# Normalising one tile of each batch on VectorE instead of ScalarE in three of four layer norms

## The chip, the cores and the metric

The kernel runs on one core of a Trainium2 chip. The metric is the device time of one execution in microseconds. Engines are named as in the profile: PE is TensorE (PEld its weight loads), DVE VectorE, ACT ScalarE, POOL GpSimd, SP SyncE, which here only issues DMAs.

## What is computed

Two transformer layers on x of shape (4, 256, 256) in float32; each layer adds a gated cross-attention or a gated linear stage and a gated mixture of experts, each behind a layer norm:

```python
def _layernorm(x, axis=-1, eps=1e-05):
    m = jnp.mean(x, axis=axis, keepdims=True)
    v = jnp.var(x, axis=axis, keepdims=True)
    return (x - m) / jnp.sqrt(v + eps)

x = x + jnp.tanh(g_xattn[0]) * _L0_xattn_ref(_layernorm(x), ...)   # 8-bit quantised linear stage
x = x + jnp.tanh(g_ffn[0]) * _L0_ffn_ref(_layernorm(x), ...)       # 8 experts, 2 chosen, and shared ones
x = x + jnp.tanh(g_xattn[1]) * _L1_xattn_ref(_layernorm(x), ...)   # attention
x = x + jnp.tanh(g_ffn[1]) * _L1_ffn_ref(_layernorm(x), ...)       # 32 experts, 4 chosen, and a shared one
```

The four layer norms are called layer norm 0 to 3 here. The change touches 1, 2 and 3.

## The kernel before

The 1024 tokens lie in eight tiles of 128 tokens (one per partition) by 256 features; two tiles make a batch, and a layer norm goes batch by batch (b = 0 to 3). `xr` holds the residual, `ln` the normalised rows, `lnT` the same transposed. Each engine has one instruction stream written out by hand, in the order of the program; semaphores are the only order between engines, and an engine's instructions start in the order written.

In one layer norm the engines hand a batch on like this:

- VectorE (`layer_norm`, L717): in step b it first updates the residual of batch b (`update`: in layer norm 1 the quantised stage's result, L877 and L884; in 2 the experts' results, L1138; in 3 the attention's result, `add_attended`, L1210, which waits for TensorE). It takes statistics of both tiles (`bn_stats` L741, `bn_aggr` L751) and writes the variance (L758), which releases GpSimd. Between these stand the small steps of the batch before: two Newton steps (L725, L746, L754) on GpSimd's root, and `nmr`, the negative mean times the reciprocal root (L761), which releases ScalarE through `norm_ready`. There is a fifth step, b = 4, for the last batch's small steps alone; it has no update.
- GpSimd (`norm_roots`, L448, the power at L446): one starting root of 128x2 per batch.
- ScalarE (`normalise`, L506): two activations per batch, one per tile, `ln = xr * rstd + nmr` with a scale and a bias per partition. In `normalise_and_turn` (L562) the copy of the batch before from PSUM to `lnT` (L569) stands behind them.
- TensorE (`turned`, L1361): waits for the batch's statistics, runs a few matmuls of zeros (`keep_busy`, L1354, counts in `WARM`), waits for both normalised tiles, transposes them (`turn_ln`, L1256), and runs the stage that uses the batch before: `router` (L1374) in layer norms 1 and 3, `attend` (L1382) in 2. Its results go back to VectorE in layer norm 3.
- SP (`rows_out`, L409): in layer norms 1 and 3 it stores each batch of `ln` to DRAM, from where GpSimd gathers rows by expert (`packed_rows`, L458). In layer norm 1 the first part of layer 1's weights is loaded by the same queue, ahead of these stores.

Layer norm 0 feeds the first stage in the same way and keeps both tiles on ScalarE. After layer norm 1 come the choice of experts and FFN 0; layer norm 2, the attention product and layer norm 3 follow one another directly; then the choice of experts and FFN 1.

Of the kernel before, what the change touches and what calls it, by code (L numbers as in the profile page):

```python
# [6 lines left out]
ALU = mybir.AluOpType  # L7
# [8 lines left out]
B, S, D = 4, 256, 256  # L16
NT = B * S // P
TPB = S // P
# [71 lines left out]
def program(nc, x, fside, ctxt, g_x, g_f, rw0, gu0, dn0a, dn0b, wqk, bqk, rw1, ebias, w1, consts, out):  # L90
    with ExitStack() as ctx:
        def sb(name, shape, dt=F32):
            return ctx.enter_context(nc.sbuf_tensor(name, shape, dt))

        def sem(name):
            return ctx.enter_context(nc.semaphore(name))
# [20 lines left out]
        xr = sb("xr", [P, NT, D])  # L117
        ln = sb("ln", [P, NT, D])
# [25 lines left out]
        rstd = sb("rstd", [P, NT])  # L144
        nmr = sb("nmr", [P, NT])
# [134 lines left out]
        rstd_ready = sem("rstd_ready")  # L280
        norm_ready = sem("norm_ready")
        normed = sem("normed")
        erec_ready = sem("erec_ready")
        fsT_ready = sem("fsT_ready")
        cxT_ready = sem("cxT_ready")
# [86 lines left out]
        def X_DONE(f, routed):  # L372

            return NT * (1 + 3 * f + routed)
# [16 lines left out]
        @block.sync  # L391
        def _(sp):
            for b in range(B):
                sp.dma_start(xr[:, TPB * b:TPB * b + TPB, :],
                             x[b].rearrange("(t p) d -> p t d", p=P)).then_inc(in_x[b], 16)
            sp.dma_start(fs, fside.rearrange("b (t p) d -> p b t d", p=P)).then_inc(in_fs, 16)
            sp.dma_start(gate[:, 0:2], g_x.partition_broadcast(P)).then_inc(in_small, 16)
            sp.dma_start(gate[:, 2:4], g_f.partition_broadcast(P)).then_inc(in_small, 16)
            sp.dma_start(eb_sb[:], ebias.partition_broadcast(P)).then_inc(in_small, 16)
            sp.dma_start(rw_sb[0][:], rw0).then_inc(in_small, 16)  # L400
            sp.dma_start(rw_sb[1][:], rw1).then_inc(in_small, 16)

            sp.wait_ge(in_fs, 16)
            sp.wait_ge(in_small, 16 * SMALL)
            sp.dma_start(gu0_sb, gu0).then_inc(in_g0, 16)
            sp.dma_start(dn0a_sb, dn0a).then_inc(in_g0, 16)
            sp.dma_start(dn0b_sb, dn0b).then_inc(in_g0, 16)

            def rows_out(f):  # L409

                by_token = ln_rows[f].rearrange("(t p) d -> p t d", p=P)
                for b in range(B):
                    sp.wait_ge(normed, NT * (1 + 2 * f) + TPB * (b + 1))
                    sp.dma_start(by_token[:, TPB * b:TPB * b + TPB, :],
                                 ln[:, TPB * b:TPB * b + TPB, :]).then_inc(ln_out[f], 16)

            def results_in(F):
                f = F.f
                by_token = results[f].rearrange("(t p k) d -> p t (k d)", k=F.chosen, p=P)
                sp.wait_ge(y_out[f], 16 * F.packed)  # L420
                for t in range(NT):
                    sp.dma_start(yk[f][:, t, :, :].rearrange("p k d -> p (k d)"), by_token[:, t]).then_inc(in_yk[f][t], 16)  # L422

            sp.wait_ge(x_done, NT)
            sp.wait_ge(attT_ready, B)
            sp.dma_start(w1_sb[:, LATE * W1:], w1[:, LATE * W1:]).then_inc(in_w1, 16)
            rows_out(0)
            results_in(F0)

            sp.wait_ge(t_y_psum[0], F0.pairs + NT)  # L430
            sp.dma_start(w1_sb[:, 0:LATE * W1], w1[:, 0:LATE * W1]).then_inc(in_w1, 16)
            rows_out(1)
            results_in(F1)
            by_tile = out.rearrange("b (t p) d -> p (b t) d", p=P)
            for t in range(NT):
                sp.wait_ge(x_done, X_DONE(1, 0) + t + 1)
                sp.dma_start(by_tile[:, t, :], xr[:, t, :]).then_inc(out_done, 16)
            sp.wait_ge(out_done, 16 * NT)
# [51 lines left out]
        def _(act):  # L490
# [14 lines left out]

            def normalise(layer, b):  # L506
                act.wait_ge(norm_ready, layer * B + b + 1)
                for t in range(TPB * b, TPB * b + TPB):
                    nc.scalar.activation(ln[:, t, :], xr[:, t, :], ACT.Identity, bias=nmr[:, t:t + 1],  # L509
                                         scale=rstd[:, t:t + 1]).then_inc(normed, 1)  # L510

# [177 lines left out]
        def _(dve):  # L689
            chain = [0]  # L690

            def tick(ins):

                chain[0] += 1
                ins.then_inc(dve_chain, 1)
                return chain[0]
# [17 lines left out]
            def tiles_of(b):  # L714
                return slice(TPB * b, TPB * b + TPB)

            def layer_norm(layer, update=None):  # L717


                def newton_starts(b):  # L720

                    last = tiles_of(b - 1)
                    dve.wait_ge(stats_ready, layer * B + b)
                    dve.wait_ge(rstd_ready, layer * B + b)
                    return tick(nc.vector.tensor_tensor(nw[:, 0, last], var[:, last], rstd0[:, last], ALU.mult))  # L725

                for b in range(B + 1):
                    now, last = tiles_of(b), tiles_of(b - 1)
                    tiles = range(NT)[now]
                    if b < B and update:  # L730
                        update(b)
                    if b >= 1 and layer:
                        vr = newton_starts(b)
                    if b < B:
                        if layer:

                            dve.wait_ge(x_done, NT * (layer - 1 if layer == 1 else layer) + TPB * (b + 1))
                        else:
                            dve.wait_ge(in_x[b], 16)
                        for t in tiles:  # L740
                            summed = tick(nc.vector.bn_stats(stats[:, t, :], xr[:, t, :]))  # L741
                    if b >= 1 and not layer:
                        vr = newton_starts(b)
                    if b >= 1:
                        dve.wait_ge(dve_chain, vr)
                        vrr = tick(nc.vector.scalar_tensor_tensor(nw[:, 1, last], nw[:, 0, last], -0.5, rstd0[:, last],  # L746
                                                                  ALU.mult, ALU.mult))
                    if b < B:
                        dve.wait_ge(dve_chain, summed)
                        for t in tiles:  # L750
                            joined = tick(nc.vector.bn_aggr(mv[:, t, :], stats[:, t, :]))  # L751
                    if b >= 1:
                        dve.wait_ge(dve_chain, vrr)
                        root = tick(nc.vector.scalar_tensor_tensor(rstd[:, last], nw[:, 1, last], 1.5, rstd0[:, last],  # L754
                                                                   ALU.add, ALU.mult))
                    if b < B:
                        dve.wait_ge(dve_chain, joined)
                        nc.vector.tensor_scalar(var[:, now], mv[:, now, 1], LN_EPS, None, ALU.add).then_inc(stats_ready, 1)  # L758
                    if b >= 1:
                        dve.wait_ge(dve_chain, root)  # L760
                        nc.vector.scalar_tensor_tensor(nmr[:, last], mv[:, last, 0], -1.0, rstd[:, last], ALU.mult,  # L761
                                                       ALU.mult).then_inc(norm_ready, 1)


            def col_max(dst, src):
# [483 lines left out]
        def _(pe):  # L1249
# [6 lines left out]
            def turn_ln(b, done):  # L1256
                for c in range(DC):
                    for t in range(TPB):
                        ins = turn(bank[b][:, S * c + P * t:S * c + P * t + P], ln[:, TPB * b + t, P * c:P * c + P], ident)
                ins.then_inc(done, 1)  # L1260
# [93 lines left out]
            def keep_busy(n):  # L1354


                zb = zero[:].bitcast(BF16)
                for _ in range(n):
                    mm(bank[5][:], zb[:, 0:P], zb)

            def turned(layer, use):  # L1361

                for b in range(B + 1):
                    if b < B:

                        pe.wait_ge(stats_ready, layer * B + b + 1)
                        keep_busy(WARM[layer][b])
                        pe.wait_ge(normed, NT * layer + TPB * (b + 1))
                        turn_ln(b, lnT_psum)
                    if b >= 1:  # L1370
                        pe.wait_ge(lnT_ready, B * (layer - 1) + b)
                        use(b - 1)
# [300 lines left out]
```

## Time and profile before

| | us |
|---|---|
| median of 3 runs | 357.52 (356.7 to 358.58) |
| the profiled execution | 357.29 |
| its span | 355.5 |
| TensorE busy | 301.4 (85%) |
| VectorE busy | 238.3 (67%) |
| ScalarE busy | 177.0 (50%) |
| GpSimd busy | 110.2 (31%) |

Busy time is counted over the whole span, and the stages have different limits; the expert loops of FFN 0 and FFN 1 take most of it. The layer norms lie at about 64 to 78 us (layer norm 1) and 175 to 202 us (layer norms 2 and 3). Times in rows count from the start of the span.

### The profile page before, as it was taken

How to read it: one execution, taken by the hardware profiler on the slowest of the kernel's cores; microseconds unless marked ns; L12 is line 12 of the kernel's file. 1: busy time of each engine (PE TensorE's matmuls, PEld its weight loads, DVE VectorE, ACT ScalarE, POOL GpSimd, SP SyncE). 2: the span in 40 equal slices, each digit the busy share in tenths (PEclk: the TensorE clock that was granted, in tenths of full speed). 3: DMA queues.
4: the chain of work that ended last, by engine and by line, in shares of the span. 5: the costliest groups of instructions: out<-in, count | busy, mean ns of one | idle time of the engine just before them, and what ended most of it. 6: DMA issues, size and time to landing. Idle time of an engine off the chain costs nothing.

```text
span 355.5 us, 6101 instructions
## 1 busy us (share of the span) xinstructions
PE 301.4 (85%) x1572; PEld 237.6 (67%) x1577; DVE 238.3 (67%) x813; ACT 177.0 (50%) x532; POOL 110.2 (31%) x123
## 2 busy tenths in 40 slices
PE   2993857697999999999679707899999999999996
PEld 1782636476876777778447505478888877877874
DVE  4889669948462333444798378458888887767756
ACT  3666647473345455443226820157677557775310
POOL 1110030200235324445033000575554046665500
PEclk9997657999999999999989958699999999999999
DMA  8892000099312111111995200232222012222296
GB/s 249 257 417 107 0 0 2 1 376 378 131 52 75 56 46 44 61 62 69 326 442 213 90 0 0 60 106 84 80 81 70 0 47 89 90 89 76 89 354 237
DMA packets 15312, 44.51 MB, mean 125 GB/s; under 512 B 3120, under 2 KB 9520, under 8 KB 14640
## 3 DMA queue, kind: packets, MB, share of 16 engines
q1 hardware_dynamic: 9200, 30.67, 22.7%
q0 software_dynamic: 4608, 12.59, 11.2%
q10 hardware_dynamic: 1472, 0.87, 1.0%
q8 instruction: 15, 0.25, 0.3%
q14 instruction: 17, 0.14, 0.1%
HBM read 34.68 MB, written 9.44 MB: 124 GB/s over the span
## 4 chain that ended last, share of the span: by engine, by line
PE 68%; DVE 19%; DMA 5%; issue 3%; ACT 2%; SPq 1%; POOL 1%; DVEq 0%; ACTq 0%; POOLq 0%
PE bank L1254 54%; PE bank L1251 11%; DMA space<-results 3%; PE bank L1459 2%; DVE amq L766 2%; DMA space<-in_ctxt 2%; DVE stats L741 2%; DVE xr L1138 1%; DVE space L810 1%; DVE space L817 1%; DVE space L859 1%; SPq L422 1%; DVE topi L905 1%; DVE space L877 1%; DMA results<-space,result_i 1%
## 5 line engine op out<-in xcount | busy, mean ns | idle before, releaser
L1254 PE MATMUL bank<-space 128*128 (+5 forms) x666 | 163.7, 385 | 3.8 <-DVE space L963 1.7
L1254 PEld LDWEIGHTS bank<-space 128*128 128x128 f32 (+2 forms) x666 | 112.5, 185 | 28.3 <-issue 4.4
L466 POOL DMA_INDIRECT space<-ln_rows,token_i x48 | 45.8, 954 | 84.7 <-PE bank L1251 33.7
L1096 DVE SCALAR_TENSOR_TENSOR space<-space,keep,bank 128x256 f32 x86 | 41.3, 480 | 40.7 <-PE bank L1254 24.8
L1251 PE MATMUL bank<-cst,space 128*128 128x128 f32 (+1 forms) x285 | 55.5, 286 | 13.2 <-DMA space<-in_ctxt 7.1
L473 POOL DMA_INDIRECT results<-space,result_i x48 | 46.8, 975 | 55.0 <-DVE space L1096 54.4
L1251 PEld LDWEIGHTS bank<-cst,space 128*128 128x128 f32 (+1 forms) x285 | 38.3, 146 | 27.3 <-issue 11.1
L622 ACT ACTIVATE space<-space 128x128 f32<-128x128 f32 x71 | 22.1, 311 | 40.7 <-DVE space L1121 40.7
L1121 DVE TENSOR_SCALAR space<-bank 128x256 f32<-128x256 f32 x71 | 30.2, 425 | 13.1 <-PE bank L1254 10.4
L580 ACT COPY space<-space 128x256 f32 x86 | 35.6, 414 | 0.4 <-ACT space L574 0.3
L628 ACT COPY space<-bank 128x128 f32<-128x128 f32 (+1 forms) x86 | 24.8, 288 | 18.7 <-PE bank L1251 18.3
L1254 PE MATMUL bank<-space,lnT 128*128 128x256 f32 (+1 forms) x128 | 31.5, 370 | 0.0
L574 ACT COPY space<-bank 128x256 f32<-128x256 f32 x48 | 18.0, 376 | 22.6 <-PE bank L1251 22.6
L446 POOL TENSOR_TENSOR rstd<-var,expo 128x2 f32<-128x2 f32 x16 | 11.8, 739 | 52.8 <-DVE var L758 52.8
L509 ACT ACTIVATE ln<-xr,nmr,rstd 128x256 f32<-128x256 f32 x32 | 17.3, 594 | 17.2 <-DVE nmr L761 17.2
L1113 DVE SCALAR_TENSOR_TENSOR space<-space,own 128x128 f32<-128x128 f32 x63 | 22.0, 350 | 4.3 <-issue 2.2
L1254 PEld LDWEIGHTS bank<-space,lnT 128*128 128x128 f32 x128 | 21.5, 191 | 3.0
L1254 PE MATMUL bank<-zero 128*128 128x512 bf16 x57 | 18.8, 461 | 5.2 <-DVE var L758 3.8
L538 ACT ACTIVATE space<-space,magic,qrc 128x256 f32<-128x256 f32 (+1 forms) x32 | 14.8, 535 | 9.9 <-DVE qrc L821 9.9
L622 ACT ACTIVATE space<-bank 128x176 f32<-128x176 f32 (+1 forms) x31 | 9.3, 301 | 12.6 <-PE bank L1254 11.8
L1254 PEld LDWEIGHTS bank<-zero 128*128 128x128 bf16 x62 | 6.6, 117 | 12.3 <-issue 4.9
L1251 PE MATMUL bank<-cst,ln 128*128 128x128 f32 x64 | 9.8, 280 | 4.0 <-ACT ln L509 3.9
(195 smaller groups left out, 369.8 us busy)
## 6 DMA issues: line engine op xcount, KB each, us to landing
space<-in_w SPq DMA_DIRECT2D x1, 6528.0 KB, 20.1
space<-in_w SPq DMA_DIRECT2D x1, 6144.0 KB, 18.2
space<-results SPq DMA_DIRECT2D x8, 512.0 KB, 7.5
space<-in_gu SPq DMA_DIRECT2D x1, 3520.0 KB, 11.2
ln_rows<-ln SPq DMA_DIRECT2D x8, 256.0 KB, 11.4
space<-results SPq DMA_DIRECT2D x8, 256.0 KB, 4.7
space<-in_dn0a SPq DMA_DIRECT2D x1, 1408.0 KB, 14.2
xr<-in_x SPq DMA_DIRECT2D x4, 256.0 KB, 5.9
```

The source lines that it names most:

```text
L466: nc.gpsimd.indirect_dma_start(xg[:, j % RING, :], None, ln_rows[f], bass.IndirectOffsetOnAxis(ap=token_i[:, j:j + 1], axis=0)).then_inc(i ...
L473: nc.gpsimd.indirect_dma_start(results[f], bass.IndirectOffsetOnAxis(ap=result_i[:, j:j + 1], axis=0), xy[:, D * j:D * j + D], None).then_ ...
L509: nc.scalar.activation(ln[:, t, :], xr[:, t, :], ACT.Identity, bias=nmr[:, t:t + 1], scale=rstd[:, t:t + 1]).then_inc(normed, 1)
L574: nc.scalar.copy(xy[:, D * (i + 1):D * (i + 2)], bank[i % 2][:, 0:D]).then_inc(t_xT_kept[F.f], 1)
L580: nc.scalar.copy(xT[:, s % 2, :, :].rearrange("p c s -> p (c s)"), xy[:, bass.ds(tiles[s] + D, D)]).then_inc(t_xT[f], 1)
L622: nc.scalar.activation(sil[:, s % 2, 0:hidden], src, ACT.Silu).then_inc(t_silu[f], 1)
L628: nc.scalar.copy(hT[:, s % 2, 0:F.h_chunks, :], bank[2 + s % 2][:, 0:P * F.h_chunks].rearrange("p (c s) -> p c s", c=F.h_chunks)).then_inc ...
L1096: nc.vector.scalar_tensor_tensor(out_tile, out_tile, keep[:, s:s + 1], bank[6 + s % 2][:, 0:D], ALU.mult, ALU.add).then_inc(t_y[f], 1)
L1113: nc.vector.scalar_tensor_tensor(hid[:, s % 2, 0:hidden], sil[:, s % 2, 0:hidden], own[:, s:s + 1], up, ALU.mult, ALU.mult).then_inc(t_h[f ...
L1121: nc.vector.tensor_scalar(clip[:, s % 2, :], bank[4 + s % 2][:, 0:2 * F.hidden], ALPHA, -ALPHA, ALU.min, ALU.max).then_inc(t_clip[f], 1)
L1251: return nc.tensor.transpose(dst, src, idn)
L1254: return nc.tensor.matmul(dst, lhsT, rhs, start=start, stop=stop)
```

## The change

In layer norms 1, 2 and 3 ScalarE normalises only the first tile of each batch. VectorE normalises the second, with one `tensor_scalar` (times `rstd`, plus `nmr`) directly behind the instruction that writes `nmr`, for which it waits. It signals through a new semaphore `normed_by_dve`. TensorE's transposes and SP's stores wait for both semaphores, with counts that fit. Layer norm 0 stays as it is.

```diff
                 for b in range(B):
-                    sp.wait_ge(normed, NT * (1 + 2 * f) + TPB * (b + 1))
+                    sp.wait_ge(normed, NT + 2 * B * f + b + 1)
+                    sp.wait_ge(normed_by_dve, 2 * B * f + b + 1)
                     sp.dma_start(by_token[:, TPB * b:TPB * b + TPB, :],
                                  ln[:, TPB * b:TPB * b + TPB, :]).then_inc(ln_out[f], 16)
...
                 act.wait_ge(norm_ready, layer * B + b + 1)
-                for t in range(TPB * b, TPB * b + TPB):
+                for t in range(TPB * b, TPB * b + (1 if layer else TPB)):
                     nc.scalar.activation(ln[:, t, :], xr[:, t, :], ACT.Identity, bias=nmr[:, t:t + 1],
                                          scale=rstd[:, t:t + 1]).then_inc(normed, 1)
...
                         nc.vector.scalar_tensor_tensor(nmr[:, last], mv[:, last, 0], -1.0, rstd[:, last], ALU.mult,
                                                        ALU.mult).then_inc(norm_ready, 1)
+                        if layer:
+                            t = TPB * b - 1
+                            dve.wait_ge(norm_ready, layer * B + b)
+                            nc.vector.tensor_scalar(ln[:, t, :], xr[:, t, :], rstd[:, t:t + 1], nmr[:, t:t + 1],
+                                                    ALU.mult, ALU.add).then_inc(normed_by_dve, 1)
...
                         pe.wait_ge(stats_ready, layer * B + b + 1)
                         keep_busy(WARM[layer][b])
-                        pe.wait_ge(normed, NT * layer + TPB * (b + 1))
+                        pe.wait_ge(normed, NT + B * (layer - 1) + b + 1)
+                        pe.wait_ge(normed_by_dve, B * (layer - 1) + b + 1)
                         turn_ln(b, lnT_psum)
```

## Rows read from the trace of the kernel before

**Rows 1.** Part 4 of the page: the chain that ended last, by engine.

```profile
PE 68%; DVE 19%; DMA 5%; issue 3%; ACT 2%; SPq 1%; POOL 1%; DVEq 0%; ACTq 0%; POOLq 0%
```

**Rows 2.** The chain in order of time, layer norm 1: start us, us, what.

```profile
73.01 1.10 ACT ln L509 x2
...
74.15 0.66 PE bank L1251 x4
```

**Rows 3.** Busy time by stretch: us; PE, PEld, DVE, ACT, POOL; PEclk, DMA share, GB/s.

```profile
64.00:73.00 9.00, 6.49 (x45) 4.38 (x45) 8.90 (x43) 4.71 (x9) 2.10 (x4) 1.00 0.27 82
74.15:78.30 4.15, 4.15 (x36) 3.89 (x37) 0.32 (x2) 3.66 (x6) 0.00 (x0) 1.00 0.94 403
...
188.10:197.00 8.90, 8.85 (x51) 7.02 (x49) 8.54 (x41) 4.90 (x10) 2.09 (x3) 1.00 0.38 154
```

**Rows 4.** Timeline, end of layer norm 1: start us, us, engine, line, operation.

```profile
72.74 0.17 DVE L758 TENSOR_SCALAR var<-mv 128x2 f32<-128x2 f32 x1
72.82 0.15 DVE L761 SCALAR_TENSOR_TENSOR nmr<-mv,rstd 128x2 f32<-128x2 f32 x1
72.99 0.69 POOL L446 TENSOR_TENSOR rstd<-var,expo 128x2 f32<-128x2 f32 x1 [2.09 <-DVE var L758]
...
73.79 0.16 DVE L725 TENSOR_TENSOR nw<-var,rstd 128x2 f32<-128x2 f32 x1 [0.82 <-POOL rstd L446]
73.98 0.16 DVE L746 SCALAR_TENSOR_TENSOR nw<-nw,rstd 128x2 f32<-128x2 f32 x1
```

**Rows 5.** Timeline, layer norm 3.

```profile
190.06 0.17 DVE L758 TENSOR_SCALAR var<-mv 128x2 f32<-128x2 f32 x1
...
191.11 0.16 DVE L725 TENSOR_TENSOR nw<-var,rstd 128x2 f32<-128x2 f32 x1
...
192.35 0.15 DVE L761 SCALAR_TENSOR_TENSOR nmr<-mv,rstd 128x2 f32<-128x2 f32 x1
...
192.67 0.88 DVE L1210 SCALAR_TENSOR_TENSOR xr<-bank,gate,xr 128x256 f32<-128x256 f32 x2 [0.17 <-PE bank L1254]
...
198.47 0.16 DVE L761 SCALAR_TENSOR_TENSOR nmr<-mv,rstd 128x2 f32<-128x2 f32 x1
...
199.91 0.63 PE L1251 MATMUL bank<-cst,ln 128*128 128x128 f32 x4
```

**Rows 6.** Groups by line: count, busy us, mean ns of one, idle before.

```profile
L1221 DVE TENSOR_SCALAR space<-space 128x256 f32<-128x256 f32 x1 | 0.3, 294 | 4.8 <-ACT space L677 4.8
L1223 DVE SCALAR_TENSOR_TENSOR space<-space 128x256 f32<-128x256 f32 x1 | 0.4, 426 | 0.0
L1138 DVE SCALAR_TENSOR_TENSOR xr<-space,prob_g,xr 128x256 f32<-128x256 f32 x16 | 6.7, 477 | 0.0
L509 ACT ACTIVATE ln<-xr,nmr,rstd 128x256 f32<-128x256 f32 x32 | 17.3, 594 | 17.2 <-DVE nmr L761 17.2
```

**Rows 7.** Timeline of POOL and DVE, 43 to 49 us.

```profile
43.71 3.08 POOL L481 TENSOR_TENSOR space<-space 128x256 f32<-128x256 f32 x4 [22.07 <-ACT space L550]
...
46.27 0.54 DVE L867 TENSOR_SCALAR gate<-gate 128x4 f32<-128x4 f32 x1
...
48.30 0.17 DVE L784 TENSOR_SCALAR amc<-am 128x8 f32<-128x8 f32 x1
```

**Rows 8.** Timeline of DVE and POOL in layer norm 2.

```profile
174.93 1.66 DVE L1138 SCALAR_TENSOR_TENSOR xr<-space,prob_g,xr 128x256 f32<-128x256 f32 x4
...
180.70 1.67 DVE L1138 SCALAR_TENSOR_TENSOR xr<-space,prob_g,xr 128x256 f32<-128x256 f32 x4
180.80 0.93 POOL L446 TENSOR_TENSOR rstd<-var,expo 128x2 f32<-128x2 f32 x1 [1.95 <-DVE var L758]
```

**Rows 9.** The chain in order of time, a VectorE instruction behind two waits.

```profile
204.18 0.02 DVEq L1224
204.21 0.04 issue
```

**Rows 10.** Timeline of POOL, the fifth gather of FFN 0.

```profile
104.84 0.95 POOL L466 DMA_INDIRECT space<-ln_rows,token_i  x1 [4.51 <-PE bank L1251]
```

More of the change, by code:

```diff
@@ L282, in program @@
         normed = sem("normed")
+        normed_by_dve = sem("normed_by_dve")
         erec_ready = sem("erec_ready")
```

## The prediction

> **What bounds the kernel now.** I read the chain of waits first, then tables of busy time by stretch, then the timeline. Over the whole span the chain lies on TensorE for 68% and on VectorE for 19% [rows 1], but the change touches only layer norms 1, 2 and 3 and what waits for them, so their stretches decide. In layer norm 1 VectorE is busy for 8.90 of the 9.00 us in which it adds the residual and takes statistics; it is the engine that sets the pace there. Only at the end does the chain leave it: to ScalarE's pair of normalising activations, 1.10 us from 73.01 to 74.11, and from there to TensorE at 74.15 [rows 2], which then works through to 78.30 without a pause (4.15 of 4.15 us) [rows 3]. Layer norm 2 ends in the same way. In layer norm 3 TensorE is busy for 8.85 and VectorE for 8.54 of 8.90 us [rows 3], and here the question is which waits for which: VectorE's additions of batch 2 waited 0.17 us for TensorE, while TensorE's last transposes of `ln` (199.91) start 1.44 us after the last `nmr` (198.47) [rows 5], little more than ScalarE's pair and its hand-overs take (0.19 + 1.10 + 0.04) [rows 2, 4].
>
> So the reader is to see two things. The pair that is split lies on the path only at the tail of each layer norm, where ScalarE can't be hidden. The work that VectorE takes over lies on an engine that is already full in the middle of it.
>
> **What the change saves.** One activation takes 0.594 us [rows 6] and the pair 1.10 us [rows 2], so with one tile left on ScalarE a batch is ready 0.51 us sooner, if VectorE's tile is no later. That counts where TensorE stands waiting for the pair: at batch 2 of layer norm 1 and near the end of layer norm 3, once each. At the tail of layer norm 2 the next thing is the attention product, but layer norm 3 starts with VectorE's own additions, so that saving is swallowed by what VectorE adds (below).
>
> **What VectorE's tile costs.** No row shows this instruction; I build it. A `tensor_scalar` of 128x256 f32 from SBUF to SBUF with immediates takes 0.294 us, against 0.426 for a two-input instruction of that shape; a column of scalars read per partition adds 0.05 (0.477 for the same form with one) [rows 6]. The new one reads two columns: 0.294 + 0.10 = 0.39 us. The lower bound is 0.29 (columns free), the upper 0.426 + 0.10 = 0.53 (no faster than a two-input form); I take 0.39, as its nearest row is the same operation and shape. Back to back, instructions of this length overlap by 0.08 (four of 0.477 in 1.66) [rows 8]. It also waits for `nmr`, which is written just ahead: dependent small steps start 0.19 apart (73.79 and 73.98), independent ones 0.08 (var at 72.74, nmr at 72.82) [rows 4]. What is queued behind it on VectorE is the next batch's residual addition, and so everything after. The delay per batch is therefore X = 0.19 + 0.39 - 0.08 - 0.08 = 0.42 us, with bounds 0.32 and 0.56.
>
> **Where X lands.** The instruction runs after batches 0, 1, 2 and 3.
> - After batch 2 VectorE waits for GpSimd's root anyway, 0.82 us [rows 4]; X = 0.42 fits in, so it costs nothing. If that root came sooner the cover would go and X would count there too.
> - After batch 3 of layer norms 1 and 3 VectorE has nothing urgent: the tile ends before ScalarE's (0.39 against 0.594, both started by the same `nmr`). Free.
> - After batches 0 and 1 it counts in full: 2X in every layer norm. After batch 3 of layer norm 2 it counts too, since the additions of layer norm 3 are next on VectorE.
>
> **Layer norm 1:** 2X - 0.51 = 0.84 - 0.51 = +0.33. TensorE waits for a second semaphore before its transposes; where two waits stand in line the extra one costs 0.02 + 0.04 [rows 9]. I count 0.06 here and 0.06 in layer norm 3 (bounds 0 and 0.12 in all).
>
> **Layer norms 2 and 3:** additions of batch 0 start 3X = 1.26 later. The next small step came 1.05 after var (190.06 to 191.11), as it did at 72.74 to 73.79 where VectorE stood waiting for GpSimd [rows 4, 5]: it is bound by GpSimd and moves along. The additions of batch 2 could have begun 0.08 after nmr (192.35), so at 192.43, and began at 192.67 [rows 5]: this slack of 0.24 is used up before X counts, and X counts again for batch 1. So nmr of batch 2 moves by 5X - 0.24 = 1.86.
>
> **GpSimd's root.** It starts 0.25 after var (72.99) [rows 4], and the new instruction would start 0.08 + 0.19 = 0.27 after it: they meet within 0.02 us. Beside VectorE's two-input additions a root took 0.93 instead of 0.69 us, while four of those additions took 1.67 against 1.66 without a root: GpSimd gave way, VectorE did not [rows 4, 8]. I take the same here: d = 0.24 for each root that VectorE stands waiting for, batch 3 of layer norms 2 and 3 (in layer norm 1 TensorE's unbroken work from 74.15 covers it). Bounds 0 and 0.24 in this case; the case in which VectorE gives way is a rival.
>
> With d, nmr of batch 3 in layer norm 3 comes 1.86 + 2 x 0.24 = 2.34 later, at 200.81. From there ScalarE starts 0.19 later (72.82 to 73.01), takes 0.594, and TensorE follows 0.04 after (74.11 to 74.15) plus 0.06: 201.69 against 199.91 [rows 2, 4 to 6], that is +1.78. What follows (router, choice of experts) hangs on it serially.
>
> **DMAs.** The stores of `ln` now wait for two semaphores on SP's queue. Those of layer norm 1 stand there behind a load of weights, which starts when VectorE's additions are done, so 2X = 0.84 later, and the stores and GpSimd's gathers of FFN 0 move with it. But the fifth gather stood waiting 4.51 us, until 104.84, for TensorE to take the first gathered tile [rows 10]; so far ahead are the four before it. I cost this at nothing under that cover; without it, 0.84 less the 0.33 by which TensorE is later itself would count. The stores of layer norm 3 run under the choice of experts, which comes between them and the gathers.
>
> **Sum.** 0.33 + 0.06 + 1.78 = +2.2 us. The profiled execution took 357.29 us in all (span 355.5); the median of the three runs is 357.52, 0.23 above. 359.5 from the one, 359.7 from the other: I forecast 359.6. With X and d at their ends: X = 0.32, no d, no second wait gives 0.13 + 0.85 = +1.0, 358.3; X = 0.56 with d gives 0.67 + 2.48 = +3.15, 360.4.
>
> **Rivals.**
> - *VectorE gives way to GpSimd.* Beside GpSimd's 128x256 products (four in 3.08 us, so the last from 46.02 to 46.79) a `tensor_scalar` of four columns that started at 46.27 took 0.54 us instead of 0.17 and ended at 46.81, with the product [rows 7]. This is the very kind of instruction that the change adds, and GpSimd's root starts 0.02 us ahead of it. Then VectorE's tile ends after the root: 0.94 after var, plus 0.02, plus 0.12 for its columns (0.294 less 0.17 of a tiny one) [rows 6, 7] = 1.08, and frees VectorE 0.84 later than before; it is also later than ScalarE's tile, so only 1.37 (74.11 less 72.74) - 1.08 = 0.29 is saved. Layer norm 1: 2 x 0.84 - 0.29 = 1.39; layer norm 3: 2 x 0.84 + 0.42 - 0.24 + 2 x 0.84 - 0.29 = 3.25; with 0.12 for the waits +4.8, 362.1. For it: rows 7. Against it: rows 8, where VectorE lost nothing beside the root itself, which handles only two columns. The Trainium skill states this as a rule (SBUF — State Buffer, section "SBUF: two separate sides"): of a VectorE instruction in a two-port mode and a GpSimd one, the one that starts first has the shared ports for its whole length and the other is blocked; rows 7 agree with it, and by it the time would be that of this rival.
> - *They don't meet:* the root keeps its 0.69, d = 0. Then the transposes of batch 2 set the end of layer norm 3: 1.86 - 0.51 + 0.06 = 1.41; in all +1.8, 359.1.
> - *Faster.* The sum is 7X - 1.26 without d and waits, so it turns at X = 0.18 per batch. If the instruction hid behind its neighbours and only the wait of 0.19 - 0.08 = 0.11 counted, it would be -0.5, 356.8. For it: nothing but the slack of 0.24 in layer norm 3 [rows 5]. Against it: 8.90 of 9.00 us busy, and no row of this shape under 0.29 [rows 3, 6].
>
> **How the numbers follow.** Forecast 0.44, VectorE gives way 0.27, they don't meet 0.22, faster 0.07. A measurement of this kernel tells about 0.5% from no change, 1.8 us. Of the forecast's case I put four fifths above that, of the third some two fifths, of the second all: slower 0.35 + 0.09 + 0.27 = 0.71, same 0.22, faster 0.07. The range reaches from below the low end of the sum (358.2) to the rival at 362.1; the forecast's own is 358.3 to 360.4.
>
> **What would show it.** In the changed profile: the new instruction at 0.39 us (0.29 to 0.53) or, where VectorE gives way, about 0.8; the root beside it at 0.93, 0.69 in the other cases; batches of layer norm 1 coming 0.42 further apart; ScalarE's last activation of layer norm 1 ending 0.33 later; TensorE's last transposes of ln some 2.1 us later than 199.91. I would be wrong if VectorE's additions of layer norm 3 kept their times, or if the time lost at 200 us were won back in the expert loop, where I assume that everything just moves.

## The result, and the profile after

The changed kernel takes 362.56 us (median; 360.77 to 365.23) where the kernel before takes 357.63 in the same comparison: ratio 1.0146, 95% interval 1.0107 to 1.0186, so 4.9 us slower. I had forecast slower, but +2.2 us and 359.6; 362.56 lies above the range, which ended at 362.1. The profiled execution of the change took 363.75 us, its span is 360.7.

VectorE's new instruction first. Its line in the changed profile (count, then shortest, median and longest in ns):

```profile
L768 DVE TENSOR_SCALAR ln<-xr,rstd,nmr x12: 412/414/414, 66.9 to 202.0; 128x256 f32<-128x256 f32 x12
```

It takes 0.41 us in all twelve places. The timeline at the end of layer norm 1, which answers to [rows 4]:

```profile
73.09 0.17 DVE L760 TENSOR_SCALAR var<-mv 128x2 f32<-128x2 f32 x1
73.16 0.16 DVE L763 SCALAR_TENSOR_TENSOR nmr<-mv,rstd 128x2 f32<-128x2 f32 x1
73.34 0.69 POOL L448 TENSOR_TENSOR rstd<-var,expo 128x2 f32<-128x2 f32 x1 [2.54 <-DVE var L760]
73.36 0.60 ACT L511 ACTIVATE ln<-xr,nmr,rstd 128x256 f32<-128x256 f32 x1 [2.17 <-DVE nmr L763]
73.36 0.41 DVE L768 TENSOR_SCALAR ln<-xr,rstd,nmr 128x256 f32<-128x256 f32 x1
...
74.14 0.16 DVE L727 TENSOR_TENSOR nw<-var,rstd 128x2 f32<-128x2 f32 x1 [0.37 <-POOL rstd L448]
```

GpSimd's root (73.34) and VectorE's tile (73.36) start 0.02 us apart, as forecast, and neither is longer for it: 0.69 and 0.41. VectorE's idle time behind them falls from 0.82 to 0.37, so after batch 2 the tile does hide. In the chain (start us, us, what) ScalarE's part of the tail is down from 1.10 [rows 2] to 0.61:

```profile
73.36 0.61 ACT ln L511
73.96 0.04 issue
74.01 0.66 PE bank L1258 x4
```

TensorE follows ScalarE after 0.04, as before; the second wait costs nothing that can be seen.

In the middle of a layer norm the cost is what was expected. The timelines of VectorE and GpSimd in layer norm 2, beside [rows 8]:

```profile
182.00 0.15 DVE L763 SCALAR_TENSOR_TENSOR nmr<-mv,rstd 128x2 f32<-128x2 f32 x1
182.20 0.41 DVE L768 TENSOR_SCALAR ln<-xr,rstd,nmr 128x256 f32<-128x256 f32 x1
182.53 1.67 DVE L1145 SCALAR_TENSOR_TENSOR xr<-space,prob_g,xr 128x256 f32<-128x256 f32 x4
...
182.18 0.70 POOL L448 TENSOR_TENSOR rstd<-var,expo 128x2 f32<-128x2 f32 x1 [1.96 <-DVE var L760]
```

From `nmr` to the next batch's additions it is 0.53 us instead of 0.08: X = 0.45. And in layer norm 3, beside [rows 5], the additions of batch 2 no longer wait for TensorE:

```profile
195.07 0.15 DVE L763 SCALAR_TENSOR_TENSOR nmr<-mv,rstd 128x2 f32<-128x2 f32 x1
...
195.58 0.87 DVE L1217 SCALAR_TENSOR_TENSOR xr<-bank,gate,xr 128x256 f32<-128x256 f32 x2
```

To see where 4.9 us go I cut every profiled execution at the starts of six VectorE instructions: the first variance of layer norm 1 (line 758 of the kernel before), the first reduction behind it (1172), the first addition of layer norm 2 (1138), the step behind ScalarE's exponential in the choice of experts for FFN 1 (1221), the table of tokens (974), the first clipping of FFN 1 (1121). Lengths in us:

| kernel | layer norm 1 | FFN 0 | layer norms 2, 3 | choice | first pairs | to the end |
|---|---|---|---|---|---|---|
| before | 13.89 | 96.60 | 28.47 | 19.89 | 8.59 | 123.62 |
| the change | 14.30 | 98.11 | 29.86 | 19.85 | 9.67 | 125.02 |

The layer norms cost 0.41 + 1.39 = 1.8 us. The rest is in stages whose instructions are the same in both kernels: 1.5 in FFN 0, 1.1 in the first pairs of FFN 1, 1.4 after them. The tables of busy time show what is different there (columns as in [rows 3]). The changed kernel, a stretch at the beginning of FFN 0, then the first pairs of FFN 1 and 8.6 us behind them:

```profile
83.00:90.00 7.00, 7.00 (x36) 5.70 (x37) 4.57 (x31) 1.86 (x7) 0.00 (x0) 0.76 0.95 362
...
226.01:235.68 9.67, 9.07 (x27) 4.48 (x27) 3.44 (x20) 1.73 (x5) 6.72 (x7) 0.50 0.29 82
235.68:244.25 8.57, 8.37 (x41) 6.87 (x40) 4.99 (x13) 5.28 (x19) 4.71 (x5) 0.89 0.27 79
```

TensorE's granted clock is 0.76 in the first (of full speed, so partly at the lower level of 1.2 GHz) and 0.50 in all of the second, with TensorE busy for 9.07 of 9.67 us. In the kernel before the whole stretch from 83 to 90 us runs at 1.00. So the question for the experiments: is that lower clock a matter of chance, or does the change bring it on?

### The profile page after: what moved, and what is told of

It is laid out like the page before. It is cut to its first block, busy times and chain, and to the rows that moved or that the text cites. A ratio compares the mean times of both kernels' runs of the same rounds, so it can differ in the third digit from the quotient of the medians.

```text
span 360.7 us, 6125 instructions
## 1 busy us (share of the span) xinstructions
PE 307.1 (85%) x1577; PEld 240.4 (67%) x1577; DVE 243.0 (67%) x825; ACT 171.4 (48%) x520; POOL 109.7 (30%) x123
## 4 chain that ended last, share of the span: by engine, by line
PE 64%; DVE 21%; DMA 5%; issue 3%; ACT 2%; POOL 1%; SPq 1%; DVEq 1%; ACTq 0%; POOLq 0%
PE bank L1261 52%; PE bank L1258 11%; DMA space<-results 3%; DVE stats L743 2%; PE bank L1467 2%; DVE amq L773 2%; DMA space<-in_ctxt 2%; DVE xr L1145 2%; DVE space L817 1%; DVE space L824 1%; DVE space L866 1%; DVE space L884 1%; SPq L424 1%; DVE mv L753 1%; DVE topi L912 1%
## 5 line engine op out<-in xcount | busy, mean ns | idle before, releaser
L1258 PEld LDWEIGHTS bank<-cst,space 128*128 128x128 f32 (+1 forms) x285 | 39.1, 149 | 28.0 <-issue 12.0
L1261 PE MATMUL bank<-space,lnT 128*128 128x256 f32 (+1 forms) x128 | 32.7, 381 | 0.0
L1261 PE MATMUL bank<-zero 128*128 128x512 bf16 x62 | 21.5, 487 | 4.3 <-DVE var L760 3.4
L511 ACT ACTIVATE ln<-xr,nmr,rstd 128x256 f32<-128x256 f32 x20 | 11.4, 598 | 24.9 <-DVE nmr L763 24.9
```

The lines of the kernel that those rows point to most:

```text
L1258: return nc.tensor.transpose(dst, src, idn)
L1261: return nc.tensor.matmul(dst, lhsT, rhs, start=start, stop=stop)
```

## Experiments

**Layer norm 1 alone, and layer norms 2 and 3 alone.** The condition for VectorE's tile, with counts that fit:

```diff
-                for t in range(TPB * b, TPB * b + (1 if layer else TPB)):
+                for t in range(TPB * b, TPB * b + (1 if layer == 1 else TPB)):
...
-                        if layer:
+                        if layer == 1:
```

and `layer >= 2` for the other.

> VectorE takes the second tile in layer norm 1 alone. Theory A (VectorE's delay and TensorE's granted clock): the instruction takes 0.41 us and delays each of batches 0 and 1 by 0.45, less 0.51 saved at the tail: the first reduction after the router (78.33 before) comes 0.4 later. If the clock of the shared front of FFN 0 falls as in the profile of the change (0.76 from 83 to 90 us) another 1.5 us is lost there, so 358.0 without and 359.5 with it; layer norms 2 and 3 and FFN 1 keep their lengths. Theory B (the loss comes from the instruction's place alone, the clock is chance): 358.0, and the runs scatter as much as those of the kernel before.

> VectorE takes the second tile in layer norms 2 and 3 alone. Theory A: layer norms 2 and 3 are 1.4 us longer; TensorE starts the choice of experts later, and if its granted clock then stays at the lower level as in the profile of the change (0.50 from 226 to 235 us, where before it was back at 1.00 by 232) another 2.5 us is lost: 361.5. FFN 0 is as before. Theory B: 359.1 and no such loss.

Ratios 1.005 (1.0027 to 1.0072; 359.75 us) and 1.0055 (1.0025 to 1.0085; 360.11), beside 357.94 for the kernel before. The lengths:

| kernel | layer norm 1 | FFN 0 | layer norms 2, 3 | choice | first pairs | to the end |
|---|---|---|---|---|---|---|
| layer norm 1 alone | 14.29 | 96.56 | 28.59 | 19.85 | 9.65 | 124.73 |
| layer norms 2 and 3 alone | 13.90 | 98.12 | 30.18 | 19.87 | 9.66 | 124.36 |

Each part lengthens its own stage (0.40 and 1.7) and the other's stays, but for 0.1. Some 0.3 of the 1.7 is not the tile: in these two kernels VectorE also pauses in batch 1 of layer norm 3, where its next small step comes 1.40 us after the variance (189.73 to 191.13 and 191.91 to 193.31) instead of 1.05 [rows 5]. Layer norm 1 alone has this pause although its layer norm 3 is that of the kernel before; what causes it no run here shows.

But the losses with the clock don't keep to my assignment: FFN 0 is long in the kernel whose layer norm 1 is untouched, and the first pairs are long, at a clock of 0.50, in the one whose layer norms 2 and 3 are untouched. The table of busy time of layer norm 1 alone:

```profile
223.02:232.67 9.65, 9.05 (x27) 4.47 (x27) 3.43 (x19) 1.73 (x5) 6.73 (x7) 0.50 0.31 82
```

So the detailed form of Theory A missed: neither loss belongs to one layer norm.

**The delay without the saving.** In the kernel before, ScalarE keeps both tiles and VectorE computes the second one besides, to no use:

```diff
+                        if layer:
+                            t = TPB * b - 1
+                            dve.wait_ge(norm_ready, layer * B + b)
+                            tick(nc.vector.tensor_scalar(unused[:], xr[:, t, :], rstd[:, t:t + 1], nmr[:, t:t + 1],
+                                                         ALU.mult, ALU.add))
```

> ScalarE keeps both tiles; VectorE computes the second tile as well, into a tile that nobody reads, at the same twelve places. This is the delay alone, without the saving. Theory A: 2 x 0.45 in layer norm 1 and 5 x 0.45 - 0.24 in layer norms 2 and 3, together +2.9 us: 360.5, and more where the clock falls for longer. If VectorE were not what sets the pace in these stages: 357.6.

361.78 us, ratio 1.0104 (1.0073 to 1.0135). Layer norm 1 takes 14.78 (+0.89, 2 x 0.45 expected), layer norms 2 and 3 30.37 (+1.90, 2.0 expected): VectorE does set the pace, and X is the price. Compared with the change, ScalarE's saving is worth 14.78 - 14.30 = 0.48 and 30.37 - 29.86 = 0.51, one tile at each tail (0.594 less the overlap). FFN 0 took 98.19 here, the first pairs 8.72.

**The split at the tails alone.** VectorE takes the second tile only where something hides it:

```diff
-                        if layer:
+                        if (layer, b - 1) in ((1, 2), (1, 3), (2, 2), (3, 2), (3, 3)):
```

and ScalarE's loop and the counts in the same way.

> VectorE takes the second tile only where its time is hidden: batches 2 and 3 of layer norms 1 and 3, batch 2 of layer norm 2. Theory A: no delay of 0.45 anywhere, ScalarE's saving of 0.51 stays at the tails: layer norm 1 is 0.5 us shorter, layer norms 2 and 3 together 0.75 (0.24 of it because VectorE no longer waits for the attention product of batch 2): 356.3 with the clock as before. A rival, that splitting a batch between two engines costs by itself (the second wait, the two semaphores): no gain, 357.6.

356.07 us, ratio 0.9957 (0.993 to 0.9984): faster than the kernel before, by 1.9 us in the medians and 1.5 by the ratio. Layer norm 1 takes 13.40 (-0.49; 0.5 expected), layer norms 2 and 3 28.05 (-0.42; 0.75 expected), FFN 0 96.46, the first pairs 8.71. What is missing in layer norm 3 is again a pause of 0.3 us in batch 1: from the small step to the statistics it is 0.39 us (190.16 to 190.55) instead of 0.09 (191.11 to 191.20 in the kernel before). So nothing here points to a cost of splitting a batch between two engines. The 0.9 us of the layer norms lie within the interval (0.2 to 0.7%, so 0.6 to 2.5 us); whether the rest of 1.9 is more than scatter this doesn't say.

**More work for TensorE where it waits.** To keep the clock up I added matmuls of zeros to the kernel before, to the change and to the split at the tails:

```diff
-WARM_TILES = 10
+WARM_TILES = 18
...
+                        if n == 0:
+                            for _ in range(10):
+                                mm(bank[7][:], zero[:].bitcast(BF16)[:, 0:P], zero[:].bitcast(BF16))
                         pe.wait_ge(h_done[f], n + 1)
...
+            keep_busy(12)
             pe.wait_ge(softplus_ready, 1)
+            keep_busy(30)
             place_choices(F1)
```

> The kernel before, with more of the idle matmuls of zeros where TensorE waits: 10 ahead of the first transpose of the shared front of FFN 0, 42 while VectorE and ScalarE choose experts for FFN 1, and some more between the small steps after it. It serves as the base for the next kernel. Both theories: FFN 0 (from the first reduction after layer norm 1 to the first addition of layer norm 2) takes 96.5 us as in the profile before, and the clock in the first pairs of FFN 1 is back sooner; 356 to 358. If the added matmuls stand in the way of real ones: over 358.

> The change with the same added matmuls. Theory A (1.8 us of VectorE's delay, the rest of the loss is stretches at the lower clock that come by chance of alignment or because TensorE starts later): against the kernel before with these matmuls it loses only the 1.8 us. Theory B (the change itself costs the whole 5 us in some place that I have not seen): it loses 5 us against that kernel too.

> The split at the tails alone (batches 2 and 3 of layer norms 1 and 3, batch 2 of layer norm 2) with the same added matmuls. Theory A: 1 us less than the kernel before with these matmuls, as the stages of the split alone showed (13.40 against 13.89 us and 28.05 against 28.47).

The ratios to the kernel before are 0.998 (0.9949 to 1.0011; 357.2 us), 1.0144 (1.0102 to 1.0187; 362.83) and 0.9997 (0.9959 to 1.0035; 358.77). So the change with them loses 5.6 us in the medians against the kernel before with them, as Theory B said, and the tails gain nothing: by the times Theory A misses in both. The profiles say otherwise:

| kernel with added matmuls | layer norm 1 | FFN 0 | layer norms 2, 3 | choice | first pairs | to the end |
|---|---|---|---|---|---|---|
| before | 13.89 | 96.46 | 28.48 | 19.24 | 8.59 | 123.85 |
| the change | 14.29 | 96.46 | 29.83 | 19.66 | 8.53 | 124.72 |
| split at the tails | 13.41 | 96.48 | 28.07 | 19.23 | 7.43 | 124.21 |

In the one execution of each that was profiled no FFN 0 is long and no first pairs are, and the change's span is 2.9 us longer (357.0 against 354.1), of which 1.75 in the layer norms. But that execution of the change is the fastest of its six, 358.76 to 364.57 us, and the twelve times of the split at the tails lie in two groups, 354.7 to 355.8 with a mean clock of 0.957 to 0.961, and 358.4 to 360.8 with 0.938 to 0.947. What a profile of the second group would show I don't know; added matmuls that run at the lower clock take nearly twice as long (four matmuls of zeros took 1.02 us in the kernel before, from 72.75, and take 1.87 at the lower clock in a profile below), and they may stand in the way of the real ones, which no run here shows. As a test of the clock this is inconclusive.

**The change again, and more profiles of both.**

> The change itself once more, for more runs on one chip beside the others: how much its time scatters and whether the profile shows the same stretches at the lower clock. Theory A: layer norm 1 takes 14.3 us and layer norms 2 and 3 29.9 again, to the tenth; FFN 0 takes 96.5 or 98.1 and the first pairs of FFN 1 8.6 or 9.7 (the lengths seen so far); 359.8 where both are short, 363 where both are long. Theory B: the same 362.6 with little scatter.

> The kernel before, one more profile. Theory A, sharpened: layer norm 1 takes 13.9 us and layer norms 2 and 3 28.5, to the tenth; FFN 0 takes 96.5 or 98.1; the first pairs of FFN 1 take 8.6 more often than 9.7. If 9.7 is as frequent as in the change (all profiles of it so far), the lower clock there has nothing to do with the change.

> The kernel before, a further profile, with the same expectations as the one ahead of it.

> The change, a third profile. Theory A, sharpened: layer norm 1 takes 14.3 us and layer norms 2 and 3 29.85, to the tenth; the first pairs of FFN 1 take 9.7 as in both profiles of it so far. If they take 8.6, the lower clock there comes by chance in either kernel.

The change again: 361.48 us, ratio 1.0117 (1.0089 to 1.0145). The further single executions: 355.91 and 356.00 us for the kernel before, 364.77 for the change. Lengths:

| kernel | layer norm 1 | FFN 0 | layer norms 2, 3 | choice | first pairs | to the end |
|---|---|---|---|---|---|---|
| before, second profile | 13.90 | 96.47 | 28.49 | 19.83 | 8.62 | 122.67 |
| before, third | 13.89 | 96.48 | 28.49 | 19.85 | 8.67 | 122.40 |
| the change, second | 14.30 | 96.44 | 29.84 | 19.86 | 9.66 | 124.16 |
| the change, third | 17.89 | 96.44 | 29.84 | 19.85 | 9.65 | 124.70 |

Two things repeat. The layer norms' lengths, to 0.02 us, but for one. And the beginning of FFN 1: 8.6 to 8.7 us in all three profiles of the kernel before, 9.65 to 9.67 in all three of the change. From the table of tokens to the end that is 132.2, 131.3 and 131.1 against 134.7, 133.8 and 134.3: 2.8 us in the mean, with the same instructions. The second profile of the kernel before, the same two stretches as in the change above:

```profile
222.81:231.43 8.62, 7.78 (x27) 3.75 (x27) 3.43 (x19) 1.69 (x5) 5.77 (x6) 0.65 0.26 77
231.43:240.00 8.57, 8.50 (x46) 6.93 (x45) 5.67 (x15) 5.79 (x22) 5.94 (x7) 1.00 0.37 102
```

Clock 0.65 and then 1.00, against 0.50 and 0.89. That this is no accident of the few profiles can be read from the mean granted clock of every execution. In all eleven of the change it is 0.905 to 0.924. In the 61 of the kernel before that were timed beside these experiments it is 0.926 to 0.938 in 49, and 0.919 to 0.923 in 12, which are 2 us slower in the median (359.7 against 357.6). So the change does bring the lower clock on; the kernel before meets it too, but seldom.

FFN 0, on the other hand, was long in one of three profiles of the change and, so far, in two other kernels: that loss comes and goes. The lower clock itself does not: in all three profiles of the change the clock falls at the end of layer norm 1 or at the start of FFN 0. In the second, whose FFN 0 is short (96.44), it only falls earlier:

```profile
78.24:81.73 3.49, 3.49 (x14) 2.73 (x13) 2.96 (x30) 1.97 (x4) 0.00 (x0) 0.51 0.90 389
```

In the kernel before TensorE is busy there for 2.59 us of 3.67 (78.33 to 82.00), so it can be slower without holding up the others; from 83 to 90 us it is busy for 6.93 of 7.00, and there the same fall of the clock costs 1.5 us. In its three profiles the kernel before has a clock of 1.00 from 62 to 177 us.

The exception, 17.89 us for layer norm 1, is the clock too. The third profile of the change, the same stretch, and the batch's transposes and the zeros ahead of them in its timeline:

```profile
64.63:82.52 17.89, 15.43 (x80) 11.89 (x79) 10.82 (x49) 7.68 (x13) 2.79 (x4) 0.72 0.56 225
```

```profile
73.32 1.87 PE L1261 MATMUL bank<-zero 128*128 128x512 bf16 x4
...
74.98 1.06 PE L1258 MATMUL bank<-cst,ln 128*128 128x128 f32 x4
...
79.06 3.42 PE L1261 MATMUL bank<-rw_sb,lnT 128*128 128x8 f32 x16
```

Four transposes take 1.06 us where they took 0.66 [rows 2], and sixteen matmuls of the router 3.42 where they took 1.90 (from 76.40 in the kernel before). TensorE's clock fell inside the layer norm, and 3.6 us were lost at once. No profile of the kernel before shows this.

**The change, with 2 us more work ahead of FFN 1.**

```diff
+            for n in range(6):
+                tick(nc.vector.scalar_tensor_tensor(unused[:, n, :], xr[:, 0, :], 0.5, xr[:, 1, :], ALU.mult, ALU.add))
             choose(F1, biased)
```

> The change, and ahead of the choice of experts for FFN 1 six VectorE instructions into tiles that nobody reads: 2.1 us more work on the path. Theory A, sharpened: from VectorE's first reduction after layer norm 1 to the table of tokens of FFN 1 the kernel before takes 145.0 us, the change 146.1 where FFN 0 is short, and this decides in how many executions TensorE begins FFN 1 at the lower clock (there the first pairs take 9.7 us instead of 8.6, and more is lost after them). A further 2.1 us then need not cost 2.1: if it moves the start of FFN 1 out of the lower stretch, the profile shows 8.6 again and the time rises by about 0.3, to 362. If the start of FFN 1 has its length whatever came before (no such dependence), the time rises by the full 2.1 over the change, to 363.6 or more.

362.65 us, ratio 1.0114 (1.008 to 1.0148): no slower than the change (1.0117 and 1.0146), although its choice of experts takes 21.86 us instead of 19.85 (and its FFN 0 is long in the profile, 98.12). In its profile the beginning of FFN 1 is short again, and the clock is that of the kernel before:

```profile
205.51:227.37 21.86, 8.93 (x56) 6.03 (x56) 17.35 (x76) 2.62 (x4) 0.00 (x0) 0.67 0.00 0
227.37:235.93 8.56, 7.71 (x27) 3.75 (x27) 3.44 (x20) 1.63 (x5) 5.78 (x6) 0.66 0.25 78
235.93:244.50 8.57, 8.53 (x46) 6.83 (x45) 5.51 (x15) 5.83 (x22) 5.90 (x7) 1.00 0.36 99
```

From the table of tokens to the end it takes 8.56 + 122.77 = 131.3 us, as the kernel before, and 3.0 less than the mean of the change. So 2.0 us more work on the path gave back 3.0 in this execution, and about its own length over all of them: in 8 of its 12 executions the mean clock is 0.928 to 0.934, above every one of the change. What the change loses at the start of FFN 1 therefore does not hang on what that stage does. It does not hang on how late the stage starts either: from the first variance of layer norm 1 to the table of tokens it is 164.1 us here and 164.0 in the third profile of the change, whose first pairs are long. What goes with the length, whichever the kernel, is where the clock falls. In the eleven profiles without added matmuls:

| first pairs | profiles | the clock falls to 0.50, us ahead of the table of tokens | it is back at 1.00, us behind it |
|---|---|---|---|
| 8.55 to 8.67 | the kernel before (three), the change with 2 us more work | 0.8 to 1.0 | 5.8 to 6.1 |
| 8.71 and 8.72 | the split at the tails, the useless tile | 3.3 and 3.0 | 6.9 and 7.2 |
| 9.65 to 9.67 | the change (three), layer norm 1 alone, layer norms 2 and 3 alone | 1.7 to 2.7 | 11.0 to 11.9 |

## Why the prediction was wrong, point by point

- **X, the price of VectorE's tile.** Right: 0.41 us instead of 0.39, X = 0.45 instead of 0.42. The row of the same operation and shape [rows 6] plus 0.05 per column of scalars was the right price.
- **Where X lands.** Right. Twice in each layer norm and once between 2 and 3; after batch 2 GpSimd's root hides it (idle time of 0.37 left of 0.82). The useless tile, which takes the saving away, shows +0.89 and +1.90.
- **Layer norm 1.** +0.41, forecast 0.33 + 0.06. The mechanism is right; that the sum is as close is partly luck, as 2X came out 0.06 larger and the 0.06 for the second wait came out at nothing.
- **GpSimd's root, d = 0.24.** Mis-sized: it measured 0. Roots beside the new tile take 0.69 to 0.70 us, though they start 0.02 ahead of it. Beside two-input additions, from which I took the 0.24, the one root of the change that still meets one at its start takes 0.89. Without d my working gave 1.41 for layer norms 2 and 3; they measured 1.36 to 1.39. So the layer norms cost what the rival *They don't meet* gave, 1.8 us in all, but not for its reason: root and tile do meet.
- **The rival in which VectorE gives way.** Refuted, although its time of 362.1 is within half a microsecond of the result: the tile is 0.41 long in all twelve places, not 0.8. Beside GpSimd's products the old pattern stands [rows 7]: in the change such a four-column `tensor_scalar` starts at 45.72 and takes 0.53 again. The Trainium skill's rule (SBUF — State Buffer, section "SBUF: two separate sides"), that the first to start holds the shared ports for its whole length, fits these rows; beside a root of two columns it does not hold, if the new tile runs in a two-port mode, which no row shows; either way the measurement decides.
- **DMAs.** The cover held. In the second profile of the change, where the clock costs FFN 0 nothing, the fifth gather of FFN 0 still waited 4.25 us for TensorE, against 4.51 [rows 10], and FFN 0 is no longer than before. (In the first it waited 6.42, as TensorE was later by what FFN 0 lost.)
- **"What follows hangs on it serially", and everything just moves.** This is the step that failed. I named the expert loop as a place where time might be won back, not lost. In the change the clock at the start of FFN 1 stays at the lower level until 11 us behind the table of tokens instead of 6, and from that table on the kernel loses 2.8 us, in all three profiles. The other two losses, 1.5 us in FFN 0 and once 3.6 us in layer norm 1, come and go. 0.41 + 1.39 + 2.8 = 4.6 us; this sum is of single profiled executions, and the medians of all show 4.9 and, in the second comparison, 4.2 by the ratio.
- **Faster.** Not at X = 0.45, but the split at the tails alone, in which X never counts, is: the saving of ScalarE's half was real.

The Trainium skill (TensorE: Matmul & The Clock Gate, section "HAM oscillation — how this bites in real kernels") describes waits of TensorE after which the next block of work begins at the lower clock. The rows agree for the wait itself: in the kernel before TensorE stands idle for 10.26 us, until 212.54, while experts are chosen, and what it runs next begins at 0.50. The first pairs are not that block: the clock is back at 1.00 from 215.55 to 222.38, in which TensorE is busy for 5.11 of 6.83 us, and falls again just ahead of them. I had seen the level of the clock in the profile before and had not asked what it would be for a stage that starts 1.8 us later.

What stays open: what decides where the clock falls, and so why a stage moved by a microsecond or two meets the lower level for longer. It is not simply lateness. From the first variance of layer norm 1 to the table of tokens the kernel before takes 158.7 to 158.9 us; the useless tile takes 163.2 and has nearly as short first pairs, while layer norm 1 alone, with 159.3, has long ones. The mean clocks tell how often executions lose by the clock, but not which of the losses each one meets.

## What to carry to other kernels

Before moving half of an engine's work to another, ask stage by stage which engine sets the pace: here the half moved saves 0.5 us at a tail and costs 0.45 at each batch in the middle, and moving it only at the tails is the better version, 1.9 us faster than the kernel before in the medians, though not with the added matmuls. When a stage is pushed later, look up the granted clock of the stages behind it as well: the same instructions can lose more there than the edit costs in its own place. And take several profiles of both kernels, and the mean clock of every execution, before a difference in an untouched stage is believed or dismissed.

## What the runs showed of the hardware that was not expected

- A VectorE `tensor_scalar` from SBUF to SBUF and a GpSimd power of 128x2, started within 0.02 us of each other, both run at their own lengths (0.41 and 0.69 to 0.70 us), while beside GpSimd's 128x256 products a `tensor_scalar` of four columns is held until the product ends (0.53 instead of 0.17).
- The first pairs of FFN 1 have two lengths for the same instructions without added matmuls, 8.55 to 8.72 and 9.65 to 9.67 us, with a mean granted clock of 0.59 to 0.66 and of 0.50. Where the clock falls ahead of them goes with which it is, and 2.0 us of useless work can bring the shorter one back.
- The same fall of the clock costs 1.5 us in one place (from 83 to 90 us, FFN 0 98.11 us) and nothing some five us earlier (78.24 to 81.73, FFN 0 96.44), where TensorE has slack.
